# A fourth buffer for the last columns of a counts row, an earlier gather and a later add in a graph transformer layer

**Trace summary.** One profiled execution on the slowest core, in us unless ns is written; L12 is line 12 of the kernel. 1 busy time (PEld: TensorE's weight loads), 2 busy tenths in 40 slices (PEclk: granted clock), 3 DMA queues, 4 the chain that ended last, 5 costly groups with the idle time before them and its releaser, 6 DMA issues.

```text
span 1295.1 us, 19783 instructions
## 1 busy us (share of the span) xinstructions
PE 1201.9 (93%) x5684; PEld 932.9 (72%) x5685; DVE 706.6 (55%) x1935; ACT 402.0 (31%) x720; POOL 235.4 (18%) x286
## 2 busy tenths in 40 slices
PE   4999988999999999999999995999999999999994
PEld 3654454787777877787778874777888888888883
DVE  6788874656554454354434526484654455447552
ACT  3333314243332342133112313322432333235331
POOL 2000010006013013201421033026411111110111
PEclk9999998999999999999999998999999999999998
DMA  9600000292554444544454165037753355338422
GB/s 350 248 1 1 1 33 1 51 258 74 166 154 92 133 143 87 96 133 135 89 95 143 54 165 147 1 56 268 218 146 56 61 144 141 55 63 245 131 50 33
DMA packets 113385, 146.16 MB, mean 113 GB/s; under 512 B 54564, under 2 KB 55298, under 8 KB 113316
## 3 DMA queue, kind: packets, MB, share of 16 engines
q1 hardware_dynamic: 68244, 99.21, 24.0%
q0 software_dynamic: 16208, 38.89, 15.3%
q10 hardware_dynamic: 28864, 7.21, 3.3%
HBM read 79.63 MB, written 55.17 MB: 104 GB/s over the span
## 4 chain that ended last, share of the span: by engine, by line
PE 62%; DMA 16%; DVE 9%; issue 6%; ACT 2%; POOL 2%; DVEq 1%; POOLq 0%; SPq 0%; ACTq 0%
PE B L2022 20%; PE B L1869 16%; PE B L1667 11%; DMA cols<-arow 6%; DMA arow<-counts,idxA 4%; PE B L1958 3%; PE B L1809 3%; PE B L1876 2%; DMA xg<-slots 2%; DMA out_rows<-y,y_tok 2%; PE B L1713 1%; PE B L2003 1%; DMA own<-hidden,idxO 1%; PE B L2061 1%; DMA counts<-rows 1%
## 5 line engine op out<-in xcount | busy, mean ns | idle before, releaser
L2022 PE MATMUL B<-GUWH,xtH 128*128 (+1 forms) x344 | 138.9, 404 | 0.8 <-DVE xtL L1487 0.8
L2022 PE MATMUL B<-GUWH,xtL 128*128 (+1 forms) x344 | 134.6, 391 | 0.0
L758 POOL DMA_INDIRECT out_rows<-y,y_tok x44 | 68.9, 1565 | 360.3 <-ACT y L1010 350.7
L2022 PE MATMUL B<-GUWL,xtH 128*128 (+1 forms) x344 | 133.8, 389 | 0.0
L1161 DVE TENSOR_SCALAR key<-iota_key,keyT,neg_win 128x320 bf16<-128x320 int16 x240 | 85.1, 354 | 0.0
L1809 PE MATMUL B<-GH,conv 128*128 128x512 f32 x210 | 84.4, 402 | 0.0
L1809 PE MATMUL B<-GL,conv 128*128 128x512 f32 x210 | 82.7, 394 | 0.0
L2022 PEld LDWEIGHTS B<-GUWH,xtL 128*128 128x128 f32 x344 | 64.6, 188 | 14.1
L2022 PE MATMUL B<-DNWH,htH 128*128 x176 | 73.0, 415 | 1.7 <-DVE htL L1487 1.7
L2022 PEld LDWEIGHTS B<-GUWH,xtH 128*128 128x128 f32 x344 | 64.7, 188 | 13.1 <-DVE xtL L1487 0.9
L2022 PEld LDWEIGHTS B<-GUWL,xtH 128*128 128x128 f32 x344 | 64.8, 188 | 11.9
(11 more groups left out here) (367 smaller groups left out, 2707.5 us busy)
## 6 DMA issues: line engine op xcount, KB each, us to landing
raw<-in_L_ffn_expert_gate_up SPq DMA_DIRECT2D x16, 1024.0 KB, 5.9
slots<-fill SPq DMA_DIRECT2D x5, 2112.0 KB, 20.3
hidden<-tr SPq DMA_DIRECT2D x40, 256.0 KB, 2.0
xg<-slots SPq DMA_DIRECT2D x34, 264.0 KB, 2.7
raw<-in_L_ffn_expert_down SPq DMA_DIRECT2D x8, 1024.0 KB, 5.8
W1R<-in_L_gnn_Wr SPq DMA_DIRECT2D x4, 1024.0 KB, 5.9
W1R<-in_L_gnn_Wl SPq DMA_DIRECT2D x4, 1024.0 KB, 9.1
W2R<-in_L_gnn_Wr SPq DMA_DIRECT2D x4, 1024.0 KB, 5.6
```

The costliest lines, as they stand in the source:

```text
L758: pool.indirect_dma_start(out=out, out_offset=bass.IndirectOffsetOnAxis(ap=y_tok[:, 0:1], axis=0), in_=y[:, :], in_offset=None, compute_op ...
L2022: last = pe.matmul(bank, rows[a][:, k, :], weights[b](k), start=k == 0 and n == 0, stop=k == KD - 1 and n == 2)
```

**Old kernel.**

- time, median of 3 (lowest, highest): 1291.12 us (1290.72, 1296.84)
- the profiled execution's own time: 1296.81 us
- its span: 1295.1 us
- TensorE busy: 1201.9 us, 93%
- VectorE, ScalarE, GpSimd busy: 55%, 31%, 18%
- chosen tiles of the second expert, 469.0 to 535.5 us: 66.5 us, TensorE busy 60.56 us
- chosen tiles of the third expert, 596.0 to 677.5 us: 81.5 us, TensorE busy 73.43 us
- four transposes of a tile's own rows, of its sums: 0.66 us, 0.44 us

**Task.**

```python
def sage_conv(h, W_l, b_l, W_r):
    aggr = segment_sum(h[src], dst, num_segments=n) * inv_deg
    return aggr @ W_l + b_l + h @ W_r

for e in range(4):                      # every expert, every node
    h = x
    for l in range(2):
        h = relu(sage_conv(h, Wl[e, l], bl[e, l], Wr[e, l]))
    expert_outs.append(h)
out = sum(top_v * expert_outs[top_i])   # only two of the four are kept per node
```

**Modification.** The semaphore `fill_made` goes and `consts` counts both signals. The last columns of a row go into a fourth buffer, `metas[3]`, at the end of the tile before they are needed and from there into `metas[0]`; `meta_ok` now says that they have left the row, `meta_cur` that they are in `metas[0]`. For an expert's first tile the next counts are gathered ahead of the own rows. In later tiles the order on GpSimd is own rows, the add of the tile two before, and the next counts. In an expert's second tile ScalarE issues the transposing DMA ahead of the two evacuations.

```diff
-    metas = [here(f"meta{s}", [P, 16], F32) for s in "BCD"]
+    metas = [here(f"meta{s}", [P, 16], F32) for s in "BCDE"]
...
         for e in range(GE):
             _, n = tiles_of(pool, e)
             g = tiles_before(pool, count, e)
-            own_rows(g, g * 3 + 3, (e + 1) * 16 * NT // 2)
-            next_counts(g, g * 3 + 4)
+            next_counts(g, g * 3 + 3)
+            own_rows(g, g * 3 + 4, (e + 1) * 16 * NT // 2)
             pool.reg_add(count, count, 1)
...
             own_rows(g, g * 3 + 2, nth=1)
             next_counts(g, g * 3 + 3)
-            add_chosen(g - 1, g * 3 + 4)
             pool.reg_add(count, count, 1)
             with pool.Fori(2, n):
...
-                own_rows(g, g * 3 + 2)
+                own_rows(g, g * 3 + 1)
+                next_added(g * 3 + 2)
                 next_counts(g, g * 3 + 3)
-                add_chosen(g - 1, g * 3 + 4)
                 pool.reg_add(count, count, 1)
             g = tiles_before(pool, count, e + 1)
-            add_chosen(g - 1, g * 3 + 2)
+            next_added(g * 3 + 1)
+            next_added(g * 3 + 2)
...
         def chosen_tile(g, nth):        # ScalarE
             if nth == 1:
+                counts_columns(g + 1)
                 sum_back(g - 1)
                 own_back(g - 1)
             elif nth > 1:
                 rows_back(g - 1)
-            if nth > 0:
                 counts_columns(g + 1)
             act.wait_ge(S["ag2_pe"], g + 1)
-            act.wait_ge(S["meta_ok"], g + 1)
+            act.wait_ge(S["meta_cur"], g + 1)
...
                 if i == 5 and e == 0:   # VectorE
                     dve.wait_ge(S["ar_in"], 16)
-                    dve.tensor_copy(metas[0][:, :], arow[:, INV:AROW]).then_inc(S["meta_ok"], 1)
+                    dve.tensor_copy(metas[0][:, :], arow[:, INV:AROW]).then_inc(S["meta_cur"], 1)
+                    dve.wait_ge(S["meta_cur"], 1)
+                    dve.sem_inc(S["meta_ok"], 1)
                     counts_taken(0)
+                if i == 7 and e == 0:
+                    dve.wait_ge(S["ar_in"], 32)
+                    dve.tensor_copy(metas[3][:, :], arow[:, INV:AROW]).then_inc(S["meta_ok"], 1)
...
                 dve.wait_ge(S["ag2_s"], g + 2)
-                dve.wait_ge(S["ar_in"], g * 16 + 32)
-                dve.tensor_copy(metas[0][:, :], arow[:, INV:AROW]).then_inc(S["meta_ok"], 1)
+                dve.wait_ge(S["meta_ok"], g + 2)
+                dve.tensor_copy(metas[0][:, :], metas[3][:, :]).then_inc(S["meta_cur"], 1)
                 next_weights(nth)
                 if nth > 0:
                     epilogue(g - 1, e, 2)
                     dve.wait_ge(S["ep_done"], g)
+                dve.wait_ge(S["meta_cur"], g + 2)
+                dve.wait_ge(S["ar_in"], g * 16 + 48)
+                dve.tensor_copy(metas[3][:, :], arow[:, INV:AROW]).then_inc(S["meta_ok"], 1)
```

More of the change, by code:

```diff
@@ L297, in program @@
         "ar_in", "ow_in", "cv_in", "cv_d", "cv_l", "ag2_half", "ag2_pe", "ag2_s", "agt_pe", "agt_h", "agt_l",
-        "owt_pe", "owt_h", "owt_l", "pr_pe", "ep_read", "ep_done", "meta_ok", "g_chain", "g_idx", "y2_added",
+        "owt_pe", "owt_h", "owt_l", "pr_pe", "ep_read", "ep_done", "meta_ok", "meta_cur", "g_chain", "g_idx", "y2_added",
         "f_lg", "f_lgdone", "f_lgt", "f_aff", "f_sel", "f_rank", "f_slots", "f_ranked",
-        "fill_made", "f_consts", "f_filled", "f_small", "f_placed", "fgt_pe", "fgt_done",
+        "f_consts", "f_filled", "f_small", "f_placed", "fgt_pe", "fgt_done",
         "prep_pe", "prep_h", "prep_l", "xg_in", "xt_tpe", "xt_h", "xt_l", "gate_pe", "up_pe",
@@ L409, in _ @@
         sp.dma_start(WQKV[:, :, :], w_qkv.rearrange("(k p) n -> p k n", p=P)).then_inc(S["wqkv_in"], 16)
-        sp.wait_ge(S["fill_made"], 1)
+        sp.wait_ge(S["consts"], 2)
         sp.dma_start(out[DUMP:DUMP + P, :], fill[:, 0:D]).then_inc(S["f_filled"], 16)
@@ L498, in _ @@
         sp.dma_start(fb[:, :], ffn_bias.partition_broadcast(P)).then_inc(S["f_small"], 16)
-        for name, value in (("cv_d", made * 2 + 2), ("meta_ok", made + 1)):
+        for name, value in (("cv_d", made * 2 + 2), ("meta_ok", made + 2)):
             wait_first(sp, name, value)
@@ L598, in _ @@
         link(pool.iota(fill[:, TCOL:TCOL + 1], pattern=[[0, 1]], base=DUMP, channel_multiplier=1, **imprecise))
-        pool.sem_inc(S["fill_made"], 1)
+        pool.sem_inc(S["consts"], 1)
         pool.memset(lg[:, :, :], -1.0)
@@ L700, in _ @@
         count = tile_counter(pool, "pool_chosen")
+        added = tile_counter(pool, "pool_added")
+        def next_added(taken):
+            add_chosen(pool.snap(added, min_val=0, max_val=GTILES - 1), taken)
+            pool.reg_add(added, added, 1)
         for e in range(GE):
```

**After the run.** Change in run time: -1.5%.

The changed kernel took 1273.29 us (median of 4, 1271.64 to 1278.52) against 1293.16 us before (median of 4): 19.9 us less, a ratio of 0.9851 with a 95% interval of 0.9811 to 0.9891. Its profiled execution took 1273.47 us with a span of 1271.8 us; that of before, 1296.81 us, was 3.7 us above its median, so the two traces lie 23.3 us apart.

The account below looks back on a forecast made before the run. The ring was to fall to about 10.6 us, leaving TensorE's 11.1 us to bound each chosen tile. Of 23.7 us of TensorE's waiting, 15 were to go from 1291 us, giving 1276 us, range 1270 to 1288.

Parts of the forecast that it names:

- the ring: Chosen tiles: counts gather, transposing DMA and next gather through one row buffer; 12.4 us before, about 10.6 us forecast.
- The ring bounds the tile, and not the place of the own rows: Chosen tiles: gathers start 12.4 us apart, while TensorE needs about 11.1 us; after the change TensorE bounds the tile.
- The fourth buffer shortens the ring: Last columns leave the row at once, so the next gather waits only for transpose and index copy, about 1.4 us.
- The turn: One round of gather, transpose and wait in chosen tiles: 3.8 + 5.4 + 1.4, about 10.6 us, under TensorE's 11.1.
- the transpose: Transposing DMA of the gathered counts in chosen tiles, taken at 5.42 us.
- The late adds: Chosen tiles on GpSimd: own rows no longer queue behind an add; TensorE's waiting for own rows was 14.4 us.
- Gathering counts ahead of an expert's first own rows: Each expert's start: takes one turn out; about 1 us per expert was left for the first own rows.
- the rival that the prediction named: Adds or VectorE's wait at a tile's end delay result buffer and sums' split, 1 us in 22 tiles: 1298 us; slower, 0.04.
- What stays: TensorE's remaining waiting: some 8 us, from about 1 us per expert for first own rows and 3.8 us for agtL.
- The sum: TensorE's waiting of 14.4 us for own rows and 9.3 us for agtL, 23.7 in all: some 8 stay, 15 go.

**Why the prediction was right, and where its terms were off.**

1276 us was forecast and 1273.29 us was measured, against 1293.16 us before. The main cause is the ring that feeds a tile with its edge counts (gather of a row, transposing DMA, conversion, copy of the row's last columns, next gather). It took 12.4 us a turn before, longer than TensorE's 10.9 us of work in a tile, and the change brought it under that; TensorE's idle time in the chosen tiles fell from 23.6 to 6.6 us. The rest of the gain in waiting went with gathering the counts of an expert's second tile ahead of the first tile's own rows.

- **The ring bounds the tile, and not the place of the own rows.** This held, and was shown: with the adds alone moved, the kernel took 1279.91 us; the same kernel with some 2 us more in each turn of the ring took 1302.61 us and turned in 12.4 us again, though TensorE waited only 4.8 us for own rows, against 14.4 us before the change. The wait then bore the name of the split sums, 21.0 us in 17 tiles. And with the adds back ahead of the own rows, the rest of the change kept, the wait for own rows stayed at 4.5 us. The profile of before named the own rows in fifteen tiles because their gather was issued behind the ring's.
- **The fourth buffer shortens the ring.** This held: alone it brought the later tiles to 10.9 us. The turn was forecast at 10.6 us, just under TensorE's. It proved shorter: with 2.34 us of added delay the ring still kept TensorE's 10.9 us, so it can turn in about 8.6 us. The mis-sized term is the transpose, taken at 5.42 us; it took 4.4 us in the median of the changed kernel, and 3.7 us in the median of the kernel with that delay. But alone the buffer brought the whole kernel only to 1286.41 us, for the reason given under the early counts.
- **The late adds were named only for freeing the own rows.** Alone they won 13 us by the ratio of 0.9902 and 15 us by the medians (1279.91 against 1294.76 us): the median transpose fell from 5.0 to 3.7 us, and the ring turned in 10.6 us with three buffers. That run's trace suggests why, though no run shows it by itself: in one tile of the second expert the own rows' gather is issued 1.7 us ahead of the transpose (496.55 and 498.24 us), where before it was issued 1.7 us behind it (494.07 and 492.35 us) and ran beside it. But this and the buffer cure the same thing: with the adds put back and the rest kept the kernel took 1275.39 us, not told apart from 1273.29 us.
- **Gathering counts ahead of an expert's first own rows was forecast to take one turn out of each expert's start, with no price of its own.** It matters far more beside the other parts. With those counts back behind the own rows the kernel took 1296.17 us and the whole gain was gone. It is not the later turns of the ring that lose there: VectorE stands at the copy of a row that is late, 25.1 us in all against 2.5 us in the changed kernel, and ScalarE stands at its transpose, ahead of the evacuation of the sums. With the transpose put back behind the evacuations as well, it took 1284.96 us (ratio 0.9960), still some 7 us slower than the late adds with the old three buffers (0.9902, the two intervals just apart): on top of the late adds and without the early counts, the fourth buffer cost time. The two waits of before also part here. The 14.4 us for own rows fell to between 3.7 and 4.8 us in each run that shortened the ring; the 9.3 us for the split sums stayed at 7.1 us with the late adds alone and 8.6 us with the buffer alone, and fell only with the early counts, to 1.8 us in the changed kernel. So the rival that the prediction named, VectorE's wait for the following row holding up the split of the sums, is real; the early counts are what keeps it away.
- **What stays.** 8 us of waiting were forecast to stay and 6.6 us did: 4.8 us for own rows, 1.8 us for the split sums, where 3.8 us were set aside.
- **The sum.** 15 us were forecast and 19.9 us came. Waiting gave 17.1 us of it (23.7 less 6.6). The sum had no term for the other part: in the pair of traces TensorE's busy time in these stages fell by 6.5 us, from 222.6 to 216.1 us. The granted clock accounts for an estimated 1.3 us of that, as it rose in two stretches and fell in one; the cause of the rest stays open.

The Trainium skill, Perfetto Trace Analysis, section Optimization Strategy, says that the same gap repeated on the engine that should be saturated can mean too few buffers. The trace agrees: some 1 us of waiting in each of fifteen tiles went with one more buffer of 16 columns. The run with the late adds alone shows that a shorter transfer in the ring can do it too.

How much the earlier transpose of an expert's second tile is worth once the counts are early was not tried.

**What to carry to other kernels.**

When a wait repeats once a tile, follow the chain of waits around one whole turn and compare the turn with the engine's work: the tile that the wait is named after may only stand behind the ring in some engine's order. Two cures of one ring don't add up, so undo each part with the other kept. And a new copy that frees a buffer early is a new wait in its engine's program, 25.1 us of VectorE's time with the buffer alone: make sure that what it copies has been fetched before the engine gets there.

**What the hardware showed that was not expected.**

The transposing DMA of a 128 x 1280 row took 5.0 us in the median before and 3.7 us when only the order of GpSimd's own DMAs was changed. The Trainium skill, DMA: Bandwidth & Descriptors, section Issuing engines are not separate DMA queues, says that DMAs of ScalarE and GpSimd run on the same 16 engines and interleave; these two medians agree with it.

A wait cost more than itself here. After TensorE had waited 2.9 us for own rows, the kernel before shows (columns as in the windows above):

```profile
645.00:650.00 5.00, 5.00 (x24) 4.14 (x23) 0.00 (x0) 0.69 (x1) 1.77 (x3) 1.00 0.88 98
650.00:655.00 5.00, 2.09 (x13) 1.63 (x12) 1.01 (x4) 0.62 (x2) 0.00 (x0) 0.94 0.54 74
655.00:660.00 5.00, 5.00 (x17) 3.93 (x17) 2.78 (x6) 0.58 (x1) 2.47 (x5) 0.72 0.22 67
```

```profile
656.45 0.63 PE L1809 MATMUL B<-GH,conv 128*128 128x512 f32 x1
656.87 0.63 PE L1809 MATMUL B<-GL,conv 128*128 128x512 f32 x1
...
658.23 0.40 PE L1809 MATMUL B<-GL,conv 128*128 128x512 f32 x1
658.46 0.40 PE L1809 MATMUL B<-GH,conv 128*128 128x512 f32 x1
```

The matmuls start 0.42 us apart and, 1.8 us later, 0.23 us apart: the lower and the higher of the two clock levels, in a stretch with a mean of 0.72. The Trainium skill, TensorE: Matmul & The Clock Gate, section What's actually happening, gives the two as 1.2 and 2.4 GHz and says that nothing lies between; the near doubling of the distance agrees.

GpSimd's smallest memsets follow each other fast: 64 of 128 x 2 elements spanned 2.41 us, 0.04 us each, where 0.14 us had been estimated from its single small operations.
